# A table scan's loads asked for across rounds, all of its pieces on ScalarE, and GpSimd's start-up reordered

**Profiler page.** One profiled execution on the slowest core, in us unless ns is written; L12 is line 12 of the kernel. 1 busy time (PEld: TensorE's weight loads), 2 busy tenths in 40 slices (PEclk: granted clock), 3 DMA queues, 4 the chain that ended last, 5 costly groups with the idle time before them and its releaser, 6 DMA issues.

```text
span 750.7 us, 18272 instructions
## 1 busy us (share of the span) xinstructions
PE 623.4 (83%) x7016; PEld 512.1 (68%) x7017; DVE 363.1 (48%) x773; ACT 291.0 (39%) x754; POOL 275.2 (37%) x360
## 2 busy tenths in 40 slices
PE   6449989898899987998219999999999999999800
PEld 3226666665667765665118999999999999999700
DVE  3635777574677754775482232333323233232145
ACT  2357567364663431543002323333233332333213
POOL 7401011010102101121113777656556565555347
PEclk9959999898999998999558999999999999999955
DMA  7684362725421312504902222222122222222143
GB/s 247 228 282 162 111 213 80 241 82 185 163 89 45 141 29 89 238 3 163 372 23 78 37 36 39 37 36 35 35 42 34 36 35 35 42 30 40 21 139 121
DMA packets 38970, 76.81 MB, mean 102 GB/s; under 512 B 8480, under 2 KB 27104, under 8 KB 36736
## 3 DMA queue, kind: packets, MB, share of 16 engines
q1 hardware_dynamic: 29184, 64.43, 24.8%
q0 software_dynamic: 9728, 11.56, 9.9%
HBM read 62.98 MB, written 12.73 MB: 101 GB/s over the span
## 4 chain that ended last, share of the span: by engine, by line
PE 46%; issue 36%; POOL 6%; DVE 5%; POOLq 4%; DMA 1%; DVEq 1%; ACT 0%; ACTq 0%
PE quad L711 21%; PE bank L722 19%; POOL rstd L830 1%; PE bank L1636 1%; PE bank L700 1%; PE quad L1607 1%; POOLq L431 1%; DVE negm L1312 1%; POOLq L429 1%; POOL region L850 1%; DVE scratch L1293 1%; POOLq L829 1%; POOL rstd_emb L830 1%; DVE work L574 1%; PE bank L1621 1%
## 5 line engine op out<-in xcount | busy, mean ns | idle before, releaser
L711 PEld LDWEIGHTS quad<-work,scratch 128*128 128x128 f32 x1376 | 162.6, 194 | 3.7 <-ACT work L456 1.6
L711 PE MATMUL quad<-work,scratch 128*128 128x128 f32 x1376 | 163.1, 278 | 1.0 <-ACT work L456 1.0
L722 PE MATMUL bank<-region,work 128*128 x688 | 155.5, 379 | 0.0
L722 PEld LDWEIGHTS bank<-region,work 128*128 128x128 f32 x688 | 127.5, 190 | 15.6
L404 POOL DMA_INDIRECT sum_rows<-work x43 | 92.7, 2155 | 104.9 <-DVE work L637 102.1
L456 ACT ACTIVATE work<-bank 128x256 f32<-128x256 f32 x43 | 16.5, 383 | 225.1 <-PE bank L700 225.1
L634 DVE TENSOR_TENSOR work<-bank,work 128x256 f32<-128x256 f32 x43 | 18.3, 425 | 171.4 <-PE bank L722 171.4
L464 ACT ACTIVATE work<-quad,scratch 128x128 f32<-128x128 f32 x344 | 93.1, 390 | 4.6 <-PE quad L711 4.6
L949 ACT ACTIVATE region<-region 128x1000 f32<-128x1000 f32 x58 | 59.7, 1036 | 48.6 <-DMA region<-table 48.2
L1134 DVE TENSOR_REDUCE work<-quad 128x4 f32<-128x1024 f32 (+1 forms) x48 | 56.6, 1221 | 26.8 <-PE quad L1420 19.7
L627 DVE TENSOR_SCALAR scratch<-region 128x2048 f32 x43 | 60.1, 1399 | 0.0
(11 more groups left out here) (227 smaller groups left out, 905.8 us busy)
## 6 DMA issues: line engine op xcount, KB each, us to landing
region<-table SPq DMA_DIRECT2D x64, 500.0 KB, 5.0
region<-w SPq DMA_DIRECT2D x16, 1024.0 KB, 9.8
region<-sum_rows SPq DMA_DIRECT2D x9, 256.0 KB, 4.9
work<-x_patches SPq DMA_DIRECT2D x8, 256.0 KB, 3.1
n_rows<-region SPq DMA_DIRECT2D x8, 256.0 KB, 2.3
sum_rows<-region SPq DMA_DIRECT2D x8, 256.0 KB, 3.4
out<-region SPq DMA_DIRECT2D x8, 256.0 KB, 2.2
work<-b SPq DMA_DIRECT2D x1, 1024.0 KB, 6.8
```

The source lines that it names most:

```text
L711: last = nc.tensor.matmul(hid[par][c // 4][:, c % 4 * P:c % 4 * P + P], w1_cur[:, par, k, c * P:c * P + P], xg_t[:, k, :], start=(k == 0), ...
L722: last = nc.tensor.matmul(y_ps[par][:, 0:D], h_t[:, par, c, :], w2_sb[:, e, c, :], start=(c == 0), stop=(c == FC - 1))
```

**Starting point.**

- measured time: 748.16 us (747.62 to 748.81)
- profiled execution's own time: 753.69 us
- its span: 750.7 us
- TensorE busy: 623.4 us (83%)
- VectorE busy: 363.1 us (48%)
- ScalarE busy: 291.0 us (39%)
- GpSimd busy: 275.2 us (37%)
- ScalarE's 58 scans (L949): 59.7 us busy, 48.6 us idle just ahead of them, 48.2 of it for the table's transfers
- granted TensorE clock, whole span: 0.915

**Task.**

```python
h = layernorm(patchify(x) @ W) * gamma                 # 8 images, 256 tokens of 256 each
scale = 1 / max(mean(abs(table)), 1e-5)                # the whole 32000 x 256 table is read
txt = (clip(round(table * scale), -1, 1) / scale)[x_txt]   # 8 x 32 text tokens
h = concat([h, txt], axis=1)                           # 8 x 288 tokens
h = h + attention(layernorm(h))    # causal over 288 tokens, 16 heads of 16, latent 64
n = layernorm(h)
h = h + layernorm(n + top2_of_8_experts(n))            # router, 8 experts 256 -> 1024 -> 256
```

**Modification.** Eight pieces in place of sixteen belong to the stretch ahead of the first round, all on ScalarE. The rounds have 10, 10, 10, 10, 10 and 6. The queue runs four pieces ahead of the scans across the borders of rounds: the first three requests of a round go out ahead of its store and image load. VectorE has no scan left. In GpSimd's program the first root goes ahead of the mask copies, the other three and the first split of the values ahead of the text mask, and the mask copies move the same bytes as float32 in place of bfloat16.

```diff
--- before.py
+++ after.py
@@ -103,7 +103,8 @@
 
 
         NTRI = 32 + 32 + RG * P + RG * P
-        tris = region[:, oo:oo + NTRI // 2].bitcast(BF16)
+        tris_f = region[:, oo:oo + NTRI // 2]
+        tris = tris_f.bitcast(BF16)
         oo += NTRI // 2
         mask_a, mask_ta = tris[:, 0:32], tris[:, 32:64]
         mask_b = tris[:, 64:64 + RG * P].rearrange("p (c k) -> p c k", c=RG)
@@ -233,8 +234,10 @@
         TUNITS = 4
         TLAG = 2
 
-        EARLY, BODY, BODIES = 16, 8, B - 2
-        assert EARLY + BODY * BODIES == NCH
+        EARLY = 8
+        ROUNDS = (10, 10, 10, 10, 10, 6)
+        FIRST = [EARLY + sum(ROUNDS[:b]) for b in range(B)]
+        assert FIRST[B - 2] == NCH and len(ROUNDS) == B - 2
 
         def load_x(eng, b):
             par = b % 2
@@ -782,15 +785,18 @@
             load_chunks(0, SLOTS)
             sp.wait_ge(s_tok, 1)
             load_x(sp, 2)
-            load_chunks(SLOTS, EARLY)
+            load_chunks(SLOTS, EARLY + SLOTS)
+
+
             for b in range(B):
+                at, end = min(FIRST[b] + SLOTS, NCH), min(FIRST[min(b + 1, B - 1)] + SLOTS, NCH)
+                load_chunks(at, min(at + 3, end))
                 if b >= 2:
                     store_n2(b - 2)
                 if b + 3 < B:
                     sp.wait_ge(s_tok, b + 2)
                     load_x(sp, b + 3)
-                if b < BODIES:
-                    load_chunks(EARLY + b * BODY, EARLY + (b + 1) * BODY)
+                load_chunks(min(at + 3, end), end)
             for s in range(SLOTS):
                 sp.wait_ge(s_scan[s], NCH // SLOTS)
             load_w1(sp, range(W1_EARLY))
@@ -858,7 +864,6 @@
             nc.gpsimd.memset(tris, 0.0)
             nc.gpsimd.memset(oz, 0.0)
             nc.gpsimd.memset(vz, 0.0)
-            nc.gpsimd.memset(mask_d[:], 0.0)
             pool.drain()
             nc.gpsimd.tensor_copy(ident_bf[:], ident[:])
             top = slice(0, 32)
@@ -881,23 +886,25 @@
                 if c:
                     nc.gpsimd.memset(mask_tb[0:1, c, 0:32 * c], 1.0)
             pool.drain()
+            embed_rstd(0)
+            pool.drain()
             for r in range(1, RG):
-                nc.gpsimd.tensor_copy(tris[32 * r:32 * r + 32, :], tris[top, :])
+                nc.gpsimd.tensor_copy(tris_f[32 * r:32 * r + 32, :], tris_f[top, :])
                 pool.drain()
+            norm_rstd(0)
             for par in range(2):
                 last = nc.gpsimd.memset(oz[:, par, HD * par:HD * par + HD], 1.0)
             last.then_inc(s_row, 1)
+            embed_rstd(1)
+            norm_rstd(1)
+            split_values(0)
+            nc.gpsimd.memset(mask_d[:], 0.0)
             for j in range(4):
                 r = slice(NT * j, NT * j + NT)
                 pool.drain()
                 nc.gpsimd.affine_select(mask_d[r, :], mask_d[r, :], [[-1, T]], ALU.is_ge, NEG, base=NI,
                                         channel_multiplier=1)
             pool.drain()
-            embed_rstd(0)
-            norm_rstd(0)
-            embed_rstd(1)
-            norm_rstd(1)
-            split_values(0)
             nc.gpsimd.memset(v_mask, 0.0)
             nc.gpsimd.memset(q_txt, 0.0).then_inc(s_mask, 1)
 
@@ -986,39 +993,40 @@
                 nc.scalar.activation(n2_t.rearrange("p k n -> p (k n)"), b_proj[:], ACT.Copy).then_inc(s_n2te, 1)
 
             def scans(b, first, last):
-                if b < BODIES:
-                    for c in range(EARLY + b * BODY + first, EARLY + b * BODY + last):
+                if b < len(ROUNDS):
+                    for c in range(FIRST[b] + first, FIRST[b] + min(last, ROUNDS[b])):
                         scan(c)
 
             for c in range(0, 4):
                 scan(c)
             norm_out(0)
             latent_out(0)
-            for c in range(8, 11):
+            for c in range(4, 6):
                 scan(c)
             queries_out(0, b_score[0])
             keys_out(0, b_score[2])
-            for c in range(11, 14):
+            for c in range(6, 8):
                 scan(c)
             for b in range(B):
                 scans(b, 0, 1)
                 if b >= 2:
                     norm2_out(b - 2)
-                scans(b, 1, 3)
+                scans(b, 1, 4)
                 if b + 1 <= B:
                     norm_out(b + 1)
                     latent_out(b + 1)
-                    scans(b, 3, 4)
+                    scans(b, 4, 5)
                     if b + 1 < B:
                         queries_out(b + 1, b_proj[:])
                     else:
                         act.wait_ge(s_q, B + 1)
                         nc.scalar.activation(q_text, b_proj[:].rearrange("p (f b n) -> p f b n", f=2, b=B),
                                              ACT.Copy, scale=SC).then_inc(s_qe, 1)
-                scans(b, 4, 6)
+                scans(b, 5, 7)
                 exps(b, 0)
-                scans(b, 6, 8)
+                scans(b, 7, 9)
                 exps(b, 1)
+                scans(b, 9, 10)
                 if b + 1 < B:
                     keys_out(b + 1, b_proj[:])
                 else:
@@ -1068,11 +1076,6 @@
 
         @block.vector
         def _(dve):
-            def scan(c):
-                dve.wait_ge(s_chunk[c % SLOTS], 16 * (c // SLOTS + 1))
-                nc.vector.tensor_reduce(part[:, c:c + 1], chunk[:, c % SLOTS, :], AX.X, ALU.add,
-                                        apply_absolute_value=True).then_inc(s_scan[c % SLOTS], 1)
-
             def norm_stats(src, via, into):
                 for i in range(IT):
                     nc.vector.bn_stats(via[:, i, :], src[i])
@@ -1231,12 +1234,8 @@
             attention_norm(0, n1)
             embed_stats(1)
             embed_norm(1)
-            for c in range(4, 8):
-                scan(c)
             values_out(0, b_score[1])
             attention_norm(1, n1)
-            for c in range(14, 16):
-                scan(c)
             dve.wait_ge(s_mx, 1)
             dve.wait_ge(s_const, NCONST)
             for b in range(B):
```

**Forecast.** Up to 300 us a chain through TensorE, VectorE and ScalarE sets the end. Start 14 plus rounds 10 less 5 for tenth scans gives 19 us: 748 - 19 = 729 us, 722 to 738 in 8 of 10 cases.

**After the run.** Change in run time: -3.4%.

The changed kernel takes 723.56 us (median of six runs, 719.39 to 726.03) against 748.48 us for the kernel before (six runs, 747.62 to 749.70): a ratio of 0.966, 95% interval 0.963 to 0.969, or 24.9 us less. The profiled executions took 753.69 us before and 726.03 us after, 5.2 and 2.5 us above these medians. Their spans are 750.7 and 724.0 us, so the two traces differ by 26.7 us, a little more than the medians.

The account below looks back on a forecast made before the run.

Parts of the forecast that it names:

- the chain: Up to 300 us, the path through TensorE, VectorE and ScalarE, taken in turn each round, that sets the end.
- The start, forecast at 14 us: Ahead of the first round: scans and the late first root delay the chain; together about 14 us, all on it.
- GpSimd's root ahead of the mask copies: Start: VectorE waits 4.0 us for the first root, given after all masks; some 2.5 us of that goes.
- the evictions: Start: ScalarE evicts the queries late, behind three scans; the keys' eviction can come about 7 us earlier.
- the maxima: Start: VectorE takes the first scores' maxima behind its own last scans, 4.6 us late.
- The mechanism in the rounds: First scan waits for a piece requested after store and image load; router's eviction stands behind it, TensorE waits 3.3 us.
- two rounds gain about 4 us each and a third about 2: 10 us: Rounds: the gain claimed once the pieces are already there when the scans need them.
- the later stretch of 29.0 us: A later round without such a stall, at clock 1.00, set against the stalled stretch of 33.7 us at 0.90.
- The tenth scan: Five rounds, between second exponentials and keys' eviction, where ScalarE has no slack: costs about 1 us each, 5 in all.
- a few us more that might come on top: TensorE's granted clock: if it gains too, a few us more are saved beyond the forecast sum.

**Why the prediction was right, and which step of it missed.**

The forecast of 729 us (722 to 738), faster with 0.95, held with 723.56 us, in part by luck, as the sum below shows. **The main cause of the 24.9 us is that scans of the table stood in front of links of the chain while their pieces were late**, in the start and in the rounds. GpSimd's reciprocal root for each embedded image marks the rounds: the third image's root ends the start, and five intervals, one a round, lie between it and the eighth image's. By the two traces the start became 14.6 us shorter and the five intervals 13.5 us in sum. With the queue's order changed alone, so that it asks for pieces four ahead across the rounds, the kernel took 730.56 us against 747.88, 17.3 us less; with the old queue order put back into the changed kernel it took 735.53, 12.0 us more. With the start's scans changed alone (eight pieces there instead of sixteen, none on VectorE, and ten in a round) it took 740.68 against 748.34, 7.7 us less. With the old GpSimd order put back into the changed kernel it took 727.45, 3.9 us more. The parts alone sum to 28.9 us and not to 24.9; by the marks, two more scans in a round cost 4.7 us over the five intervals without stalls and 1.6 with them, which is most of the difference.

**The start, forecast at 14 us, measured 14.6.** The third image's root comes at 51.43 us instead of 66.05. GpSimd's root ahead of the mask copies is 3.2 us of it, forecast as 2.5. The scans are 11.9 us when changed alone, forecast as 7 for the evictions and 4.6 for the maxima; the trace of that run shows 6.7 and 4.4. So the row by row reading held, as closely as single traces can tell: starts of the same program differ by 1.1 us (66.05 and 64.94) and by 1.8 us (51.43 and 49.59).

**The mechanism in the rounds was as forecast.** In the kernel before, SyncE's queue reached a round's first piece only behind a store and a load of another image, ScalarE's first scan waited 5.7 us for it, the router's eviction stood behind that scan, and TensorE idled up to 3.33 us. Moving that eviction ahead of the scan, with the queue's order as before, brought 10.1 us (737.80 against 747.88). The Trainium skill, page "TensorE: Matmul & The Clock Gate", section "Architectural detail: the array is 16× 32×32, not 1× 128×128", says of the two engines that "ACT/DVE are strict FIFO"; by that rule the trace agrees, as the eviction, whose input was ready at 166.6 us, began at 171.13 behind a scan that waited.

**The step that failed is the size of the rounds' gain: "two rounds gain about 4 us each and a third about 2: 10 us".** The queue's order alone shortened the five intervals from 154.1 to 135.9 us, by 18.1. The yardstick was wrong: the forecast took the later stretch of 29.0 us as what a round without a stall lasts, but that stretch holds the steps of the table's mean beside the round's own: 502 matmul records against 478. Between the same two roots it takes 29.6 us in the kernel before and 29.6 with the queue ahead, so there was nothing in it to gain. An undisturbed round with eight scans takes 27.25 us. Against that, the intervals of 29.4, 33.3, 33.7 and 30.9 us had an excess of 2.2, 6.1, 6.4 and 3.6 us over it, and one of them, 29.4, had been counted as clean although TensorE waits 2.09 us in it.

**The tenth scan, forecast to cost 1 us in each of five rounds, costs 3.9 us in all.** It stands between a round's second exponentials and the keys' eviction. In the changed kernel a round takes 28.1 us; with that scan moved behind the last exponentials, and nothing else, the rounds take 27.2 to 27.7 after a first of 26.9, and the kernel 716.52 us. Four of the five rounds gain 0.87 us and one 0.43. ScalarE has room for ten scans a round, and the cost was the place in front of the keys' eviction. Size and place were as forecast.

**The sum, and the luck in it.** With 14.6 us in the start and 18.1 in the rounds, less 4 for the tenth scan, it is 28.7 us up to the eighth image's root, where the traces show 28.1. Taken from the median of 748.5 us, 28.1 would give 720.4 us, below the range of 722 to 738. Behind that root, in the text rows and the experts, the trace of the changed kernel is 1.4 us longer than that of the kernel before, and the traces differ by 1.8 us more than the medians. No run here assigns these 3.2 us; the stretch behind the root varies by up to 4.5 us between executions of these kernels. They hid part of the 8 us by which the rounds' gain was forecast too small.

**Nearly half of what a stalled round lost was the clock.** The forecast did not price it by itself, and named it only as a few us that might come on top. In the kernel before, TensorE idled 3.33 us ahead of the router's product, and over the 7.3 us that followed its granted clock was 0.53, near the lower of its two levels, 1.2 of 2.4 GHz; the same 478 matmuls then kept it busy 30.16 us in the round, against 27.05 with the queue ahead and a clock of 1.00. The stall of 3.3 us so cost 6.4. The Trainium skill, page "TensorE: Matmul & The Clock Gate", section "What's actually happening", says that "the default state is throttled, and activity releases the throttle"; the trace agrees, as the clock comes back within the round once the matmuls run again: a group of 16 products for the scores takes 2.09 us right behind the stall, and another of the same shapes 1.15 us some 6 us later.

**What to carry to other kernels.**

When a queue serves several streams, look at what stands ahead of the first request of a round and ask for it in the round before: the bandwidth was there (the transfers' share of the DMA engines was 0.44 in a stalled round and 0.58 with the queue ahead), and 17.3 us were lost to order. Work that fills an engine's gaps belongs where the chain does not pass through that engine, behind its last link of the round and not between two links; one scan moved by one line was worth 0.9 us a round. To price a stall, compare with a stretch of the same instruction counts, and add what the slower clock behind it takes.

**What the runs showed of the hardware.**

Stalls of nearly the same length had very different prices. Of TensorE's four waits at the router in the kernel before, those of 3.12 and 3.33 us were followed by stretches at the lower clock and rounds of 33.3 and 33.7 us. That of 2.09 us kept a clock of 1.00, in a round of 29.4 us, and yet the shorter one of 2.00 us was followed by scores that took 1.41 us instead of 1.15, and by a clock of 0.94 over a round of 30.9 us. In the changed kernel with the old queue order a wait of 1.79 us stood ahead of scores that took 1.78 us. So the length of a wait alone does not tell its price here. Three of the four waits, and the scores behind the last of them:

```profile
107.78 1.06 PE L1518 MATMUL bank<-work,region 128*128 128x8 f32 x8 [2.09 <-ACT region L986]
...
138.22 1.87 PE L1518 MATMUL bank<-work,region 128*128 128x8 f32 x8 [3.12 <-ACT region L986]
...
204.13 1.06 PE L1518 MATMUL bank<-work,region 128*128 128x8 f32 x8 [2.00 <-ACT region L986]
...
205.38 1.41 PE L1420 MATMUL quad<-scratch 32*128 32x256 f32 x16
```

The start varies in the same way. The changed kernel as it is and the one with its tenth scan moved are the same program up to 49 us, and from 30.9 to 40 us, where both begin the first scores, their granted clocks are 0.50 and 0.51. From 40 to 45 us they are 0.60 and 1.00. The same products in that stretch show the two levels; first the kernel after, then the other.

```profile
40.35 1.97 PE L1346 MATMUL bank<-work 128*64 128x256 f32 x4 [0.69 <-ACT work L961]
...
42.62 1.78 PE L1419 MATMUL quad<-scratch 32*128 32x256 f32 x16
```

```profile
40.14 1.08 PE L1346 MATMUL bank<-work 128*64 128x256 f32 x4 [0.69 <-ACT work L961]
...
41.41 1.15 PE L1419 MATMUL quad<-scratch 32*128 32x256 f32 x16
```

The clock rose some 4 us earlier in one execution (an estimate from the two shares of 40 to 45 us), and the third image's root came at 49.59 us instead of 51.43. A difference of 2 us between two single traces of this kernel is thus not evidence; the intervals between the marks are better, as they agree to 0.02 us in three rounds running where no piece is late and the clock is full.
